# A fused patch-embedding, RWKV and mixture-of-experts layer: rows turned by TensorE in place of the DMA, with a new order table

## Chip, core and metric

One core of one Trainium2 chip. The metric is the device time of one execution, in microseconds. The kernel is written in raw Bass: every engine has its own instruction stream, and every dependence is a semaphore wait that stands in the code.

## The reference

64 images; of each, 256 windows of 20 x 20 x 3 become tokens of 192 channels, with a class token and 32 text tokens in all 289. The sequence goes through two residual steps, each behind a layer norm.

```python
h = tokens(x) @ proj_w.T ; h = concat(cls, h) + pos ; h = concat(h, txt)
h = h + attn(layernorm(h))      # k, v, r of x mixed with the row before; scan over 289 rows; r * wkv @ Wo
h = h + ffn(layernorm(h))       # softmax router, 4 of 16 experts out of 4 of 8 groups, and one shared expert
# expert: (silu(x @ Wu + bu) * (x @ Wg + bg)) @ Wd + bd, weighted and summed
```

## The kernel before

**Tiling.** Two images make a pair: 578 rows in 5 tiles of 128. 32 pairs run through lanes of work, one pair a lane and step: P (patch product of the pair that comes), F (`expand`, first norm, k, v, r), W (the scan, `proj`, second norm), S (logits of the router, shared expert), R and Q (routing and scattering of two pairs, every second step), T and U (table of a chunk of 4 pairs), then, eight steps and more behind, the blocks M and the combining C. Each step so works on several pairs.

**Blocks.** The rows of a chunk of 4 pairs are scattered into a DRAM region by expert (GpSimd, `expert_rows<-x_rows`, 20 indirect DMAs a pair). A chunk has NB = 52 blocks of 256 rows of one expert, 13 a step, 416 in all. For block n TensorE does up and gate (`block_up(n)`, 10 f16 matmuls of 256 columns), then down of block n-2 (`block_down`, a bias product and a f32 product for each half of 128 rows; a f32 product stands in the trace as two matmul records). ScalarE does `block_silu(n)` and the copy `block_out(n-2)`, VectorE `block_gate(n)`. SyncE loads rows three blocks ahead and stores results. At the end GpSimd takes four rows per token back (`taken<-expert_out`, 20 indirect DMAs a pair), and VectorE adds them (`mix0` to `mix3`).

**Turning.** A matmul needs the channels on partitions, the rows lie in rows. In three places a transposing DMA turns them: the block load (line 539: 256 x 384 f16 from DRAM into `xb`, four buffers), and for the first and second norm five tiles each (line 493: `x1_rows` or `x_rows` in SBUF into `turned1` or `turned2`). All three are issued by SyncE.

**Order.** Nothing decides at run time. `PE_PLAN`, `ACT_PLAN`, `DVE_PLAN`, `POOL_PLAN`, `SP_PLAN` give each piece of work a place in a step of UNITS = 34 units; a place below 0 or above 34 means the step before or after. `program()` sorts them and puts the 13 blocks of a step between them, evenly spaced, from `M_AT` on. Every engine works through its list in order, so a wait holds up all that stands behind it.

**PSUM.** `upgate` has two banks, `y_ps` two, `route_ps` one, and `lanes_ps` three, which the lanes' matmuls on TensorE use in turn: the use k waits until the reader of use k-3 (`READER`) is done. Line 1211 is `expand`, 1222 k, v, r, 1233 `proj`, 1243 logits, 1259 the shared expert's down.

```python
for _, _, lane, name, n in program(PE_PLAN, s, M_AT["PE"]):
    if lane == "M":
        experts[n] = block_up(n)
        if n >= 2:
            block_down(n - 2, experts.pop(n - 2))
```

Of the kernel before, what the change touches and what calls it, by code (L numbers as in the profile page):

```python
# [54 lines left out]
XLEAD, XBUF, YBUF, ABUF = 3, 4, 3, 3  # L55
# [44 lines left out]
PE_PLAN = {-0.94: "F.expand0", 2.98: "S.logits0 S.logits1", 7.79: "F.expand1", 9.13: "F.expand2",  # L100
            10.39: "P.patch0 P.patch1 P.patch2", 13.5: "W.proj0 S.up0", 15.18: "S.gate0", 15.61: "W.proj1 S.up1 S.gate1 W.proj2",
            18.97: "S.down0 S.down1", 21.26: "F.k0 F.k1 F.k2 R.rank F.r0", 24.28: "S.down2 F.r1", 27.65: "F.r2", 28.99: "F.v0",
            32.83: "F.v1 F.v2", 42.68: "T.which", 48.29: "T.bias"}
# [64 lines left out]
READER.update({f"expand{i}": ("dve", f"h1_{i}") for i in range(3)})  # L168
READER.update({f"{q}{g}": ("act", f"{q}{g}") for q in "kvr" for g in range(3)})
# [11 lines left out]
def program(plan, step, m_at):  # L181
# [27 lines left out]
STEPS = range(-2, LAST_STEP + 1)  # L209
# [7 lines left out]
def build_fusion(nc, pixels, txt, pos, cls_token, patch_w, wkvr, wo, gate_w, wu, wg, wd, swu, swg, swd, bu, bg,  # L217
                 bd, sbd, gate_b, gate_bias, params, onehot, ident16, before16, ones16, resets, fixed, shared_row, out):
    out_rows = out.rearrange("(n b) t c -> n (b t) c", b=2)
    with ExitStack() as ctx:  # L220
# [86 lines left out]
        xb = [sb(f"xb{i}", [128, 3, BLK], F16) for i in range(XBUF)]  # L307
# [15 lines left out]
        y_ps = ctx.enter_context(nc.psum_tensor("y_ps", [128, 2, 512], F32))  # L323
# [29 lines left out]
        turned1_in, turned2_in = sem("turned1_in"), sem("turned2_in")  # L353
# [1040 lines left out]
```

## Time and profile before

| | |
|---|---|
| median of 2 runs | 3035.41 us (3035.26 to 3035.56) |
| the profiled execution's own time | 3029.07 us |
| its span | 3026.6 us |
| mean granted TensorE clock | 0.882 |
| TensorE busy | 2407.3 us, 80% |
| VectorE | 1957.2 us, 65% |
| GpSimd | 1547.8 us, 51% |
| ScalarE | 1087.3 us, 36% |
| hardware DMA queue | 46.8% of 16 engines |

The profile is one execution. Busy times count instructions of an engine from start to end; matmuls overlap, so the distance from start to start says more of a matmul's price than its duration. PE is TensorE, PEld its weight loads, DVE VectorE, ACT ScalarE, POOL GpSimd, SPq the queue of SyncE. A releaser behind `<-` is what a waiting instruction got last.

### The profile page before, as it was taken

The numbers are of one execution on the slowest core, as the hardware profiler recorded it, in microseconds if no ns is written. First come the engines' busy times: TensorE is split into PE (matmuls) and PEld (weight loads), VectorE is DVE, ScalarE is ACT, GpSimd is POOL, SyncE is SP. The second block draws the span as 40 slices with busy tenths as digits, with TensorE's granted clock in tenths as the row PEclk, the third lists the DMA queues.
The fourth block names the chain that finished last, engine by engine and source line by source line (L and its number), as shares of the span: only waits on it lengthen the run. The fifth ranks groups of instructions, "written<-read, shape, count | busy, mean of one in ns | idle before, by whom it ended". The sixth has DMA issues, their size and how long they took to land. (4 is left out here: it accounts for less than half of the span.)

```text
span 3026.6 us, 53073 instructions
## 1 busy us (share of the span) xinstructions
PE 2407.3 (80%) x15480; PEld 1756.2 (58%) x15480; DVE 1957.2 (65%) x5154; ACT 1087.3 (36%) x2427; POOL 1547.8 (51%) x1553
## 2 busy tenths in 40 slices
PE   0677666999999999989898999899898978869800
PEld 0555555676766666666666666666666655546500
DVE  3367586767576868677785868686868776513322
ACT  1223333443444443434443444344343444223300
POOL 0011534333327574747475566657474747575555
PEclk9878778998999998989999899999999988779955
DMA  6211334565646685758676686658575866789932
GB/s 138 44 39 47 93 89 110 125 133 123 163 104 167 151 210 135 177 128 207 148 173 150 167 194 152 165 130 210 133 172 131 207 133 154 175 207 213 203 86 83
DMA packets 721499, 436.50 MB, mean 144 GB/s; under 512 B 502230, under 2 KB 694652, under 8 KB 715345
## 3 DMA queue, kind: packets, MB, share of 16 engines
q1 hardware_dynamic: 663889, 319.37, 46.8%
q0 software_dynamic: 57344, 113.75, 14.2%
q8 instruction: 146, 2.39, 0.3%
q14 instruction: 120, 0.98, 0.1%
HBM read 150.87 MB, written 193.90 MB: 114 GB/s over the span
## 5 line engine op out<-in xcount | busy, mean ns | idle before, releaser
L616 POOL DMA_INDIRECT expert_rows<-x_rows,slot_no x640 | 661.4, 1033 | 300.0 <-issue 184.4
L633 POOL DMA_INDIRECT taken<-expert_out,y_no x640 | 650.4, 1016 | 319.4 <-issue 179.4
L1311 PE MATMUL y_ps<-dn,act_out 128*128 x1664 | 529.7, 402 | 0.0
L1190 PE MATMUL lanes_ps<-patch,early_buf 120*93 120x192 f32 (+1 forms) x1920 | 340.3, 339 | 120.3 <-DMA early_buf<-in_pixels 98.5
L1190 PEld LDWEIGHTS lanes_ps<-patch,early_buf 120*93 120x93 f32 (+1 forms) x1920 | 319.8, 168 | 136.1 <-issue 100.0
L1143 DVE SCALAR_TENSOR_TENSOR acc<-taken,weight,acc 128x192 f32<-128x192 f32 (+1 forms) x640 | 223.3, 414 | 230.5 <-DMA taken<-expert_out,y_no 224.8
L752 ACT ACTIVATE y_sb<-y_ps 128x384 f32<-128x384 f32 x416 | 203.8, 490 | 393.4 <-PE y_ps L1311 273.8
L1222 PE MATMUL lanes_ps<-turned,kvr_Ah 128*128 128x289 f16 (+3 forms) x1536 | 304.0, 299 | 42.8 <-DMA turned<-x_rows 30.7
L1154 DVE SCALAR_TENSOR_TENSOR act_out<-upgate,bias_b,silu 128x256 f32<-128x256 f32 x416 | 193.1, 470 | 201.6 <-ACT silu L744 199.9
L1311 PEld LDWEIGHTS y_ps<-dn,act_out 128*128 128x128 f32 x1664 | 266.0, 201 | 85.3 <-issue 17.3
L744 ACT ACTIVATE silu<-upgate,bias_b 128x256 f32<-128x256 f32 x416 | 196.2, 472 | 294.6 <-PE upgate L1190 285.6
L591 POOL TENSOR_TENSOR rstd<-veps,half 128x5 f32<-128x5 f32 x64 | 78.8, 1231 | 423.5 <-DVE veps L894 422.6
L600 POOL TENSOR_TENSOR ev<-scan_buf,v 128x289 f32<-128x289 f32 x96 | 73.5, 765 | 428.4 <-ACT scan_buf L694 225.2
L1190 PE MATMUL upgate<-xb,up_Ah 128*128 128x256 f16 x832 | 176.3, 297 | 109.7 <-DVE act_out L1154 62.7
L1309 PE MATMUL y_ps<-bias,which 64*128 64x192 f16 x832 | 219.1, 263 | 0.0
L1222 PE MATMUL lanes_ps<-turned,kvr_Al 128*128 128x289 f16 (+3 forms) x768 | 213.7, 295 | 0.0
L1222 PE MATMUL lanes_ps<-turned,kvr_Bh 128*128 128x289 f16 (+3 forms) x768 | 213.3, 295 | 0.0
L1222 PE MATMUL lanes_ps<-turned,kvr_Bl 128*128 128x289 f16 (+3 forms) x768 | 213.2, 294 | 0.0
L1222 PEld LDWEIGHTS lanes_ps<-turned,kvr_Ah 128*128 128x128 f16 (+1 forms) x1536 | 145.0, 106 | 105.2 <-issue 59.0
L981 DVE TENSOR_TENSOR hs<-lanes_ps,hs 128x384 f32<-128x384 f32 (+1 forms) x96 | 47.0, 490 | 245.8 <-PE lanes_ps L1259 244.7
L1309 PEld LDWEIGHTS y_ps<-bias,which 64*128 64x128 f16 x832 | 77.8, 93 | 204.6 <-issue 202.3
L931 DVE RECIPROCAL mrun<-mrun 128x289 f32<-128x289 f32 x96 | 187.4, 1952 | 0.7
(225 smaller groups left out, 4966.4 us busy)
## 6 DMA issues: line engine op xcount, KB each, us to landing
expert_out<-y_sb SPq DMA_DIRECT2D x416, 192.0 KB
early_buf<-in_pixels SPq DMA_DIRECT2D x32, 1303.1 KB, 9.2
expert_rows<-expert_rows SPq DMA_DIRECT2D x128, 192.0 KB
token_sums<-hs SPq DMA_DIRECT2D x32, 480.0 KB, 3.4
acc<-token_sums SPq DMA_DIRECT2D x32, 480.0 KB, 4.3
out<-acc SPq DMA_DIRECT2D x32, 384.0 KB
expert_rows<-x_rows,slot_no POOLq DMA_INDIRECT x640
taken<-expert_out,y_no POOLq DMA_INDIRECT x640
```

The costliest lines, as they stand in the source:

```text
L591: pool.tensor_tensor(rstd[k][:, :], veps[k][:, :], half[:, :], ALU.pow).then_inc((pool_f, pool_w)[k], 1)
L616: pool.indirect_dma_start(out=x_dram[:, :], in_=x_rows[pair % XRING][0:rows, t, :], in_offset=None, out_offset=bass.IndirectOffsetOnAxis(a ...
L633: pool.indirect_dma_start(out=taken[j % TBUF][0:rows, t, :], out_offset=None, in_=y_dram[n // CP % Y_REGIONS][:, :], in_offset=bass.Indire ...
L744: act.activation(silu[m % 2][:, :], upgate[:, m % 2, 0, :], ACT.Silu, bias=bias_b[c % 2][:, 0, b:b + 1])\
L752: act.activation(y_sb[m % YBUF][:, :, :].rearrange("p k d -> p (k d)"), y_ps[:, m % 2, 0:2 * D], ACT.Copy)\
L931: dve.reciprocal(mrun[:, g, 1:SEQ + 1], mrun[:, g, 1:SEQ + 1]).then_inc(dve_w, 1)
L1143: dve.scalar_tensor_tensor(out=acc[0:rows, t, :], in0=taken[j % TBUF][0:rows, t, :], scalar=pick_of(weight, n, t, j)[0:rows], in1=acc[0:ro ...
L1154: dve.scalar_tensor_tensor(out=act_out[m % ABUF][:, :], in0=upgate[:, m % 2, 1, :], scalar=bias_b[c % 2][:, 1, b:b + 1], in1=silu[m % 2][: ...
L1190: mm = pe.matmul(dst, lhsT, rhs, start=(i == 0), stop=(i == len(terms) - 1))
L1222: mm = pe.matmul(out_ps[ps, k:SEQ], kvr_w[w][:, k, q, ws], turned1[:, i, cs], start=(k == 0 and m == 0), stop=(k == 1 and m == 4), skip_gr ...
L1309: pe.matmul(dst, which[c % 2][:, b:b + 1].to_broadcast([64, 128]), bias16[:, 2 * HID:2 * HID + D], start=(k == 0), stop=False, skip_group_ ...
L1311: mm = pe.matmul(dst, act_out[m % ABUF][:, k * 128:(k + 1) * 128], dn[:, e, :], start=False, stop=True, skip_group_check=True)
```

## The change

**Turning.** The three transposing DMAs go. Block rows are loaded plainly into `xr` (three buffers), TensorE transposes them in six pieces of 128 x 128 into one PSUM bank `xt_ps` (`block_turn(n+1)`, right behind `block_up(n)`), and ScalarE copies 768 columns at once into `xb` (two buffers, `block_x(n+1)`, right behind `block_silu(n)`). The norms' rows are transposed by `turn1_0` to `turn1_2` and `turn2_0` to `turn2_2` (2, 2 and 1 tiles, three pieces a tile) into the `lanes_ps` banks and copied by ScalarE (`turned1_0` and so on). The lanes' uses of the three banks rise from 27 to 33 a step.

**Down.** `y_ps` has one bank in place of two, since `xt_ps` takes one; so down of block n waits for the copy of block n-1. One bias product of 384 columns replaces two of 192.

**Order.** All five tables are new. The 13 evenly spaced blocks a step become 26 places in two steps (`M_TIMES`). The second scatter of a routing group (`Q.scatter1`) moves from the end of the even step to the end of the odd step behind it.

```diff
-XLEAD, XBUF, YBUF, ABUF = 3, 4, 3, 3
+XLEAD, XBUF, XT, YBUF, ABUF = 3, 3, 2, 3, 3
...
-M_AT = {"PE": 1.95, "ACT": 1.82, "DVE": 1.75, "SP": 2.9, "POOL": 0.3}
+M_AT = {"SP": 12.17, "POOL": 0.78, "ACT": 5.6, "DVE": 10.06, "PE": 7.99}
...
-POOL_PLAN = {-5.16: "Q.scatter1", 1.39: "W.shares0 W.shares1 W.shares2 C.take1", 7.05: "F.rstd1", 9: "W.rstd2 C.take2 C.take3",
-            37.62: "B.take0", 42.61: "R.scatter0"}
+POOL_PLAN = {8.066: "F.rstd1 W.shares0 C.take1", 16.643: "W.shares1 W.shares2 C.take2 C.take3 W.rstd2 Q.scatter1",
+            37.65: "R.scatter0", 48.937: "B.take0"}
...
-    for i in range(PER_STEP):
-        late, place = divmod(m_at + i, PER_STEP)
-        m = PER_STEP * (step - int(late) - M_LAG) + i
-        if 0 <= m < NB * CHUNKS:
-            out.append((UNITS * place / PER_STEP, 0, "M", "", m))
+    start = (step - M_LAG) * UNITS
+    for k in range(-2, 2):
+        for i, t in enumerate(M_TIMES):
+            m = ((step - M_LAG) // 2 + k) * len(M_TIMES) + i
+            place = (m // len(M_TIMES)) * 2 * UNITS + t + m_at - start
+            if 0 <= place < UNITS and 0 <= m < NB * CHUNKS:
+                out.append((place, 0, "M", "", m))
...
-                    for t in range(NT):
-                        src = x1_rows[:, t, :] if k == 1 else x_rows[n % XRING][:, t, :]
-                        sp.dma_start_transpose(dst[:, :, t * 128:(t + 1) * 128], src).then_inc(done, 16)
...
-                sp.dma_start_transpose(xb[m % XBUF][:, :, :], x_dram[bass.ds(row, BLK), :]).then_inc(xb_in[m % XBUF], 16)
+                sp.dma_start(xr[m % XBUF][:, :, :], x_dram[bass.ds(row, BLK), :].rearrange("(k p) d -> p k d", p=128)).then_inc(xb_in[m % XBUF], 16)
...
+            def block_x(m):
+                act.wait_ge(x_turned, m + 1)
+                if m >= XT:
+
+                    act.wait_ge(gate_ready, m - XT + 1)
+                act.activation(xb[m % XT][:, :, :], xt_ps[:, 0:3 * BLK].rearrange("p (c t) -> p c t", c=3), ACT.Copy).then_inc(x_copied, 1)
...
                     if lane == "M":
+                        if n == 0:
+                            block_x(0)
                         block_silu(n)
+                        if n + 1 < last:
+                            block_x(n + 1)
...
+                    for j, t in enumerate(ts):
+                        for c in range(3):
+                            mm = pe.transpose(out_ps.bitcast(F16)[:, c * w + j * 128:c * w + (j + 1) * 128],
+                                              rows[:, t, c * 128:(c + 1) * 128], id16[:, :])
...
-                pe.wait_ge(xb_in[m % XBUF], 16 * (m // XBUF + 1))
+                pe.wait_ge(x_copied, m + 1)
...
+            def block_turn(m):
+                pe.wait_ge(xb_in[m % XBUF], 16 * (m // XBUF + 1))
+                if m >= 1:
+
+                    pe.wait_ge(x_copied, m)
+                for k in range(BLK // 128):
+                    for i in range(3):
+                        mm = pe.transpose(xt_ps[:, i * BLK + k * 128:i * BLK + (k + 1) * 128], xr[m % XBUF][:, k, i * 128:(i + 1) * 128],
+                                          id16[:, :])
+                mm.then_inc(x_turned, 1)
...
-                if m >= 2:
-
-                    pe.wait_ge(y_moved, m - 1)
+                if m >= 1:
+
+                    pe.wait_ge(y_moved, m)
                 pe.wait_ge(gated, m + 1)
+                pe.matmul(y_ps[:, 0:2 * D].rearrange("p (k d) -> p k d", k=2), which[c % 2][:, b:b + 1].to_broadcast([64, 128]),
+                          bias16[:, 2 * HID:2 * HID + D].unsqueeze(1).to_broadcast([64, 2, D]), start=True, stop=False,
+                          skip_group_check=True)
                 for k in range(2):
-                    dst = y_ps[:, m % 2, k * D:(k + 1) * D]
-                    pe.matmul(dst, which[c % 2][:, b:b + 1].to_broadcast([64, 128]), bias16[:, 2 * HID:2 * HID + D],
-                              start=(k == 0), stop=False, skip_group_check=True)
+                    dst = y_ps[:, k * D:(k + 1) * D]
```

TensorE, the end of a block's gate and the down of the block two before, in the program before (`REGISTER_ALU` and `ISA` only set registers and wait):

```order
L1190 MATMUL upgate<-xb,gt_Bh 128x256
L1190 REGISTER_ALU
L1190 MATMUL upgate<-xb,gt_Bl 128x256
L1309 MATMUL y_ps<-bias,which 128x192
L1311 ISA
L1311 MATMUL y_ps<-dn,act_out 128x192
L1309 MATMUL y_ps<-bias,which 128x192
L1311 MATMUL y_ps<-dn,act_out 128x192
```

and now:

```order
L1206 MATMUL upgate<-xb,gt_Bh 128x256
L1206 REGISTER_ALU
L1206 MATMUL upgate<-xb,gt_Bl 128x256
L1338 MATMUL xt_ps<-id,xr 128x128 x6
L1348 MATMUL y_ps<-bias,which 128x384
L1353 ISA
L1353 MATMUL y_ps<-dn,act_out 128x192 x2
```

The six transposes of the next block stand between gate and down, and the two f32 products follow each other.

ScalarE at the end of the F lane's work, from a block on, before (`scan_buf<-k` are the four relus of the W lane, `scan_buf<-scan_buf x4` and `r<-r` its exps, `v` the copy that frees a bank for `expand0`):

```order
L744 ACTIVATE silu<-upgate,bias_b 128x256
L752 ACTIVATE y_sb<-y_ps 128x384
L694 ACT_TABLE_LOAD
L694 ACTIVATE scan_buf<-scan_buf 128x289 x4
L695 ACTIVATE r<-r 128x289
L684 ACTIVATE scan_buf<-k 128x289
L685 ACTIVATE scan_buf<-k 128x289
L686 ACTIVATE scan_buf<-k,wplusu 128x289
L687 ACTIVATE scan_buf<-k,minusc 128x289
L676 ACTIVATE v<-lanes_ps 128x289
L694 ACTIVATE scan_buf<-scan_buf 128x289 x4
```

and now, from the same four relus on:

```order
L678 ACTIVATE scan_buf<-k 128x289
L679 ACTIVATE scan_buf<-k 128x289
L680 ACTIVATE scan_buf<-k,wplusu 128x289
L681 ACTIVATE scan_buf<-k,minusc 128x289
L670 ACTIVATE r<-lanes_ps 128x289
L688 ACT_TABLE_LOAD
L688 ACTIVATE scan_buf<-scan_buf 128x289 x4
L689 ACTIVATE r<-r 128x289
L670 ACTIVATE v<-lanes_ps 128x289
L749 ACT_TABLE_LOAD
L749 ACTIVATE silu<-upgate,bias_b 128x256
L757 ACTIVATE xb<-xt_ps 128x768
```

The exps of one group alone stand ahead of the first v copy; the next four relus and a block follow it.

GpSimd near the start of an odd step, before (`x20` is one pair's scatter; the rstd ahead of it is the first norm's, the one behind it the second's):

```order
L633 DMA taken<-expert_out,y_no 128x192 x4
L633 DMA taken<-expert_out,y_no 66x192
L591 TENSOR_TENSOR rstd<-veps,half 128x5
L616 DMA expert_rows<-x_rows,slot_no 82432x384 x20
L591 TENSOR_TENSOR rstd<-veps,half 128x5
L633 DMA taken<-expert_out,y_no 128x192 x4
L633 DMA taken<-expert_out,y_no 66x192
```

and now:

```order
L627 DMA taken<-expert_out,y_no 66x192
L585 TENSOR_TENSOR rstd<-veps,half 128x5
L610 DMA expert_rows<-x_rows,slot_no 82432x384 x20
L585 TENSOR_TENSOR rstd<-veps,half 128x5
L594 TENSOR_TENSOR ev<-scan_buf,v 128x289
L595 TENSOR_TENSOR k<-scan_buf,v 128x289
L627 DMA taken<-expert_out,y_no 128x192 x4
L627 DMA taken<-expert_out,y_no 66x192
```

The scatter now stands ahead of the first norm's rstd, which is the row behind it.

## Rows read from the trace of the kernel before

**Rows 1.** Stretch, length, busy PE, PEld, DVE, ACT, POOL, clock, DMA share, GB/s
```profile
0.00:509.20 509.20, 299.51 (x1844) 231.97 (x1845) 302.31 (x753) 134.21 (x314) 130.16 (x146) 0.84 0.32 78
509.20:2357.10 1847.90, 1677.34 (x11085) 1235.32 (x11082) 1355.10 (x3596) 779.36 (x1741) 1008.83 (x992) 0.93 0.67 156
...
2717.90:2866.00 148.10, 139.31 (x834) 93.13 (x835) 51.73 (x133) 49.82 (x104) 78.17 (x82) 0.94 0.94 209
```

**Rows 2.** SyncE's issue of the pixel load: duration ns, first and last start
```profile
L462 SPq DMA_DIRECT2D early_buf<-in_pixels x24: 618/624/1131, 509.2 to 2357.1; - x24
```

**Rows 3.** Waits of TensorE, 1000 to 2200 us: total, times, longest
```profile
PE lanes_ps L1211 <- ACT v L676: 37.6, 15, 3.6
PE upgate L1190 <- DVE act_out L1154: 32.8, 13, 5.8
PE lanes_ps L1233 <- DVE y_lo L863: 28.1, 14, 2.9
PE upgate L1190 <- DMA xb<-expert_rows: 6.8, 7, 1.9
```

**Rows 4.** ScalarE in order of time: start, us, operation, [idle before <- releaser]
```profile
1285.41 0.44 ACT L684 ACTIVATE scan_buf<-k 128x289 f32<-128x289 f32 x1
...
1286.94 0.39 ACT L676 ACTIVATE r<-lanes_ps 128x289 f32<-128x289 f32 x1
...
1289.28 1.28 ACT L694 ACT_TABLE_LOAD   x1
...
1293.78 0.39 ACT L676 ACTIVATE v<-lanes_ps 128x289 f32<-128x289 f32 x1
```

**Rows 5.** TensorE in order of time, the first matmul of expand0
```profile
1294.22 0.26 PE L1211 MATMUL lanes_ps<-y_hi,sel 93*128 93x192 f16 x1 [2.13 <-ACT v L676]
```

**Rows 6.** TensorE, the end of a block's up and gate, and its down
```profile
1283.19 0.27 PE L1190 MATMUL upgate<-xb,gt_Bh 128*128 128x256 f16 x1
1283.30 0.27 PE L1190 MATMUL upgate<-xb,gt_Bl 128*128 128x256 f16 x1
1283.51 0.25 PE L1309 MATMUL y_ps<-bias,which 64*128 64x192 f16 x1
1283.69 0.59 PE L1311 MATMUL y_ps<-dn,act_out 128*128 x2
...
1284.40 0.59 PE L1311 MATMUL y_ps<-dn,act_out 128*128 x2
1284.83 0.41 PE L1222 MATMUL lanes_ps<-turned,kvr_Ah 128*128 128x289 f16 x2
```

**Rows 7.** TensorE, matmuls of 16 columns of the router's logits
```profile
1225.87 0.17 PE L1243 MATMUL lanes_ps<-gw_Al,turned 128*128 128x16 f16 x1
...
1225.92 0.17 PE L1243 MATMUL lanes_ps<-gw_Bl,turned 128*128 128x16 f16 x1
```

**Rows 8.** TensorE, two f32 products of proj in a row
```profile
2556.84 0.49 PE L1233 MATMUL lanes_ps<-wo_A,ev 128*128 128x192 f32 x2
2557.17 0.49 PE L1233 MATMUL lanes_ps<-wo_B,o_B 128*128 128x192 f32 x2
```

**Rows 9.** ScalarE, a copy of 640 columns
```profile
1282.12 0.74 ACT L708 ACTIVATE x_rows<-xn 128x640 f16<-128x640 f32 x1 [1.34 <-DVE xn L901]
```

**Rows 10.** All engines, one block with no lane work beside it
```profile
2728.34 0.38 PE L1190 MATMUL upgate<-xb,up_Ah 128*128 128x256 f16 x2
...
2729.63 0.47 ACT L744 ACTIVATE silu<-upgate,bias_b 128x256 f32<-128x256 f32 x1 [0.60 <-PE upgate L1190]
...
2730.85 0.38 PE L1190 MATMUL upgate<-xb,up_Ah 128*128 128x256 f16 x2
```

**Rows 11.** GpSimd, the first scatters of the last pairs
```profile
2636.97 1.03 POOL L616 DMA_INDIRECT expert_rows<-x_rows,slot_no  x1 [0.37 <-DVE slot_no L1070]
2638.31 0.97 POOL L616 DMA_INDIRECT expert_rows<-x_rows,slot_no  x1 [0.31 <-issue]
```

**Rows 12.** Waits of TensorE, 120 to 500 us
```profile
PE lanes_ps L1222 <- DMA turned<-x_rows: 30.7, 7, 12.0
```

More of the change, by code:

```diff
@@ L94 @@
 SELECTED = selected()
-M_AT = {"PE": 1.95, "ACT": 1.82, "DVE": 1.75, "SP": 2.9, "POOL": 0.3}
+M_TIMES = [5.9, 8.22, 9.13, 13.1, 14.75, 16.44, 20.17, 23.17, 26.16, 30.73, 32.21, 33.5, 35.21, 38.86, 40.96, 47.37, 48.03, 53.29, 54.91, 57.44, 59.29, 65.6, 66.42, 67.73, 72.44, 73.48]
+M_AT = {"SP": 12.17, "POOL": 0.78, "ACT": 5.6, "DVE": 10.06, "PE": 7.99}
 LANES = {"P": 2, "F": 1, "W": 0, "S": -1, "C": -C_LAG, "B": 1 - C_LAG, "Z": -1 - C_LAG}
[L100 to L103, printed above, removed]
@@ L113 @@
-POOL_PLAN = {-5.16: "Q.scatter1", 1.39: "W.shares0 W.shares1 W.shares2 C.take1", 7.05: "F.rstd1", 9: "W.rstd2 C.take2 C.take3",
-            37.62: "B.take0", 42.61: "R.scatter0"}
-SP_PLAN = {-1.5: "S.turn2", 3.12: "U.tails0", 6.46: "Z.store", 8.16: "U.tails1", 12.37: "U.tails2 C.load", 19.34: "F.turn1",
-            21.24: "U.tails3", 24.12: "P.txt S.store", 33.45: "P.pixels", 38.46: "T.spread"}
+PE_PLAN = {-11.143: "S.turn2_0", -8.248: "S.turn2_1 S.turn2_2", -5.762: "S.logits0 S.logits1", -1.981: "F.expand0",
[3 rows of a table added]
+            31.608: "F.v2", 35.352: "T.which", 41.85: "T.bias"}
@@ L168 @@
 READER.update({f"expand{i}": ("dve", f"h1_{i}") for i in range(3)})
+READER.update({f"turn{k}_{g}": ("act", f"turned{k}_{g}") for k in (1, 2) for g in range(3)})
 READER.update({f"{q}{g}": ("act", f"{q}{g}") for q in "kvr" for g in range(3)})
@@ L200, in program @@
                 out.append((st_, k, lane, name, step_ // CP - 1))
[L201 to L205 removed]
+    start = (step - M_LAG) * UNITS
[5 more added lines that the diff above has]
+                out.append((place, 0, "M", "", m))
     return sorted(out)
[L209 removed]
+STEPS = range(-4, LAST_STEP + 3)
 def at(order, name, n):
@@ L305, in build_fusion @@
         bias_b = [sb(f"bias_b{p}", [128, 2, NB]) for p in range(2)]
-        xb = [sb(f"xb{i}", [128, 3, BLK], F16) for i in range(XBUF)]
+        xr = [sb(f"xr{i}", [128, BLK // 128, XROW], F16) for i in range(XBUF)]
+        xb = [sb(f"xb{i}", [128, 3, BLK], F16) for i in range(XT)]
         silu = [sb(f"silu{i}", [128, BLK]) for i in range(2)]
@@ L695, in step @@
                     act.activation(kvr["r"][:, g, :], kvr["r"][:, g, :], ACT.Exp, scale=-1.0).then_inc(act_w, 1)
+                if name[:6] == "turned":
+                    k, g = int(name[6]), int(name[8])
+                    ts = TILE_GROUPS[g]
+                    w = 128 * len(ts)
+                    dst, mine, lane_, last = ((turned1, act_f, "F", "v2"), (turned2, act_s, "S", "gate1"))[k - 1]
+                    act.wait_ge((pe_f, pe_s)[k - 1], at(PE[lane_], f"turn{k}_{g}", n))
+                    if later and g == 0:
+                        act.wait_ge((pe_f, pe_s)[k - 1], at(PE[lane_], last, n - 1))
+                    act.activation(dst[:, :, ts[0] * 128:ts[0] * 128 + w],
+                                   bank(f"turn{k}_{g}").bitcast(F16)[:, 0:3 * w].rearrange("p (c t) -> p c t", c=3), ACT.Copy).then_inc(mine, 1)
                 if name[:5] == "xhigh":
@@ L1289, in block_up @@
                 e = expert_of(m)
-                x5 = [xb[m % XBUF][:, i, :] for i in (0, 1, 0, 2, 2)]
-                pe.wait_ge(xb_in[m % XBUF], 16 * (m // XBUF + 1))
+                x5 = [xb[m % XT][:, i, :] for i in (0, 1, 0, 2, 2)]
+                pe.wait_ge(x_copied, m + 1)
                 if m >= 2:
@@ L1319, in _ @@
                     if lane == "M":
+                        if n == 0:
+                            block_turn(0)
                         experts[n] = block_up(n)
+                        if n + 1 < last:
+                            block_turn(n + 1)
                         if n >= 2:
```

48 lines of the change are left out of this document (24 added, 24 removed), and 15 rows, old and new, of tables (ACT_PLAN, DVE_PLAN, PE_PLAN).

## The prediction

> **What bounds the kernel now.** I read the busy table in long stretches first. Between 509.2 and 2357.1 us TensorE is busy 1677.34 of 1847.90 us (91%), VectorE 1355.10 (73%), GpSimd 1008.83 (55%), ScalarE 779.36 (42%), the DMA engines 67% [rows 1]. The pixel load is issued once a step, 24 times from 509.2 to 2357.1 us, so 23 steps take 1847.9 us: 80.3 us each [rows 2]. In such a step TensorE idles 170.6/23 = 7.4 us, and its granted clock is 0.93: of its two levels, 1.2 and 2.4 GHz, the lower holds for about 14% of the time, which costs at most 0.07 x 80.3 = 5.6 us.
>
> Next the waits of TensorE, from 1000 to 2200 us (15 steps). Four carry nearly all: `expand0` for ScalarE's copy of v, 37.6 us (2.5 a step); the block's up product for VectorE's gate product act_out, 32.8 (2.2); `proj0` for y_lo, 28.1 (1.9); the up product for the block's DMA, 6.8 (0.45) [rows 3]. One case of the first shows its kind. After its block copy ScalarE does four relus (1285.41 to 1286.94), the r copy, a block, an exp table load, five exps, four more relus, and only then copies v0 at 1293.78; TensorE, ready 2.13 us before, starts `expand0` at 1294.22 [rows 4, 5]. Nobody is short of time there: the order is wrong. So TensorE bounds the steady part, by its work and by waits in a fixed order, and the DMA turns are hardly on its path.
>
> **The price of TensorE's turns.** Each block gets 6 transposes and each layer norm 15, so a step gets 13 x 6 + 30 = 108. The trace has none. What matters where they stand in a row is the distance from start to start. For 128 x 128 f16 weights and 256 columns it is 0.11 us (1283.19 to 1283.30) [rows 6], for 16 columns 0.025 us (1225.87 to 1225.92 in two) [rows 7]. 128 columns lie between: 0.42 ns a column gives 0.055 us, and I take that. 108 x 0.055 = 5.9 us a step; bounds 2.7 and 11.9.
>
> The lone duration in the same rows is longer, 0.17 us for 16 columns and 0.27 for 256 [rows 6, 7]. The Trainium skill, page "TensorE: Matmul & The Clock Gate", section "Part 4: PE-mode transpose", speaks against this change: it gives about 275 ns for a 128 x 128 transpose inside a kernel and says that the faster clock does not come on for them. By 0.275 us the 108 would be an estimated 29.7 us a step. No run here shows a transpose yet.
>
> **What TensorE saves.** Down for a block is two halves, each bias then product: it starts at 1283.51, and what follows starts at 1284.83, 1.32 us in all [rows 6]. Now one bias product of 384 columns stands ahead of both. From bias to product is 0.18 us; 192 columns more add 0.08; a f32 product followed by another takes 0.33 (2556.84 to 2557.17) [rows 8]; the last, 0.43 (1284.40 to 1284.83) [rows 6]. Sum 1.02, so 0.30 saved, 3.9 us a step; bounds 1.0 (only the product's own 80 ns go) and 4.5. Net on TensorE: 5.9 - 3.9 = +2.0 us a step, bounds -1.8 and +10.9.
>
> **ScalarE.** 13 copies of 768 columns and, for the norms, four of 768 and two of 384 are new. A copy of 640 columns takes 0.74 us [rows 9]. By the column that makes 0.89 for 768, and with a fixed part as in silu's 0.47 for 256 [rows 10] 0.83: I take 0.86, and 0.5 for 384. 13 x 0.86 + 4 x 0.86 + 2 x 0.5 = 15.6 us a step. ScalarE rises from 779.36/23 = 33.9 to 49.5 of 80 us. Hidden, if the copy is ready before the next up product. One block's copy is made during the block before it, so lane work between two blocks covers it; where blocks stand alone nothing does. There the chain is: up starts; silu starts 1.29 us later (2728.34 to 2729.63) and takes 0.36 of ScalarE; the copy, 0.80; 0.1 for the release: 2.55 to 2.65 us, against 2.51 between blocks now [rows 10]. I take +0.14 for each of the last 52.
>
> **DMA and SyncE.** 23 transposing issues a step go or become plain ones. Of this only the 0.45 us of late blocks [rows 3] lies on TensorE's path, and I leave it in the idling that stays. The single y bank makes down(n-2) wait for the copy of block n-3, which lies a whole block back: nothing, unless ScalarE is late.
>
> **What the new order does to the waits.** Walk the same place in the new order. TensorE, from a block's end: logits (25 x 0.025 = 0.6 us), r2 (20 matmuls of 289 columns at 0.42 ns a column, 2.4), v0 and v1 (10 each, 1.2 and 1.2), a block (2.5), v2 (2.4), then `expand0`: 10.3 us. ScalarE from its block copy: four relus 1.5 (1285.41 to 1286.94), r 0.4, table load and exps 3.0 (the 4.5 from 1289.28 to 1293.78, less four relus) [rows 4], v0 0.3: 5.2 us, because the second four relus and a block now stand behind v0. The 2.5 us go. `proj0` stood one block behind the patches; `up0` in its place has one more block (2.5 us) ahead of it, against waits of 2.0: they go mostly. The pairs of blocks with nothing between them, around the logits, are gone from steady steps; their 2.2 us go mostly. New ones come. Both scatters now fall near the odd step: 20 issues at 0.97 + 0.31 = 1.28 us [rows 11] stand ahead of rstd1 there, 26 us, and slots is done late in the even step; I find rstd1 some 5 us late, 2.3 us of it covered by the division on VectorE, so perhaps 3 us every second step reach TensorE. The take after it is late for mix0 by about as much. With jitter I leave 4.0 us of idling where 7.6 stand: -3.6. Fewer pauses also mean fewer falls of the clock: -1.5 of the 5.6 (bounds +7 and -4).
>
> **The ends.** Until 509 us steps take 64 to 69 us with TensorE far from full; it waits 30.7 us there for the DMA turn of the first norm, 7 times [rows 12]. Half of it should come back, the rest turning into the next wait: -15 (bounds 0 and -31). At the end, the slots of the last pairs are ready at 2636.97 [rows 11], and GpSimd then does 40 scatters and the takes of ten pairs, so nothing but its own chain and the last 52 blocks counts, which fill the 148.1 us from 2717.90 [rows 1]. The second scatter now stands behind the takes of pair 22, and the take of pair 23 behind it. I get the last 52 blocks some 15 us later, 8 us of it given back because three more blocks are left for after that point; 52 x 0.14 = 7 on top: about +14 (bounds -10 and +40).
>
> **Sum.** A steady step: +2.0 - 3.6 - 1.5 = -3.1 us; 24 such steps: -74. With -15 and +14: -75. The profiled execution took 3029.1 (span 3026.6); it becomes 2954. The median shown, 3035.4, is 6.3 us above it, so about 2960.
>
> **Rivals.**
> A. *The order gives nothing back.* The stalls move instead of going, only the work is added: 24 x 2.0 = +48, with the ends +47: 3082. For it: the old order was laid out by the same kind of table, and idles 7.4 us. Against it: the walk above finds the old wait to within 0.5 us and no such one in the new order. Between this and the forecast, with half of the stalls gone, lies 3020.
> B. *The round trip through ScalarE, slower.* Up of block n+1 now needs a copy that ScalarE makes after silu of block n; before, it needed only silu and gate of n-1. Three times a step ScalarE sits in an exp section (table load, exps and relus from 1289.28 on in [rows 4]), and a block that comes up in it waits. At 2.5 us each, 3 a step, it costs +7.5; with the -3.1 that is +4.4 x 24 = +106, and 0.3 us more a block in the last 52: about 3155. It decides from the point where ScalarE's section behind a block is longer than TensorE's lane work there. Against it: in the walked place TensorE has 4.5 us and more between those blocks.
> C. *Transposes don't behave as matmuls of 128 columns.* (i) If the clock falls as where TensorE idles more, to the 0.84 of the first 509 us [rows 1], a step gains 0.09 x 80 = 7.2 us: -3.1 + 1.5 + 7.2 = +5.6, so 3175. (ii) If each costs its lone time, between 0.17 and 0.27 us, say 0.22: 108 x 0.165 = 17.8 more a step, over all 32 steps +570, so 3500 and more. The page cited above claims both; the rows show neither, only that f16 matmuls overlap.
>
> **Chances.** Forecast 0.57 (its own range 2890 to 2985); A and what lies between 0.27 (3000 to 3090); B 0.10; C 0.06. About 2% (61 us) is what a measurement of this kernel can tell from no change. Under 2975 is faster: 0.57; A's cases are within: 0.27; B and C are slower: 0.16. The range for 8 in 10 leaves out B and C but for its edge, and a case where the stalls and the clock loss go nearly whole: 2870 to 3100.
>
> **What would show it.** Right: pixel loads 76 to 78 us apart in the steady part; transposes at about 0.055 us from start to start; bias-to-next 1.0 us for a block's down; no wait of `expand0` for v; TensorE's idling under 5 us a step; granted clock 0.93 or more; waits of VectorE's xn for rstd in every second step. Wrong: `upgate` waiting for the copy into xb by more than 2 us a step (B), a clock under 0.9 or transposes over 0.1 us apart (C), steps of 80 us or more with other waits of the same total (A), or an end after the last table that is over 40 us longer.

## The result

The changed kernel takes 2870.55 us (median of 2 runs, 2869.18 to 2871.92) in place of 3035.41: a ratio of 0.946, 95% interval 0.942 to 0.950. That is 165 us faster; 75 were forecast. The profiled execution has a span of 2866.8 us.

The stretches of the kernel after, columns as in [rows 1]: length, busy PE, PEld, DVE, ACT, POOL, granted clock, DMA share, GB/s. The last row is the stretch of the last 52 blocks.

```profile
0.00:528.20 528.20, 328.53 (x2198) 258.87 (x2199) 347.30 (x840) 174.09 (x386) 134.44 (x153) 0.85 0.26 67
528.20:2167.10 1638.90, 1569.13 (x12721) 1288.31 (x12718) 1297.04 (x3400) 1035.71 (x2087) 976.48 (x968) 0.98 0.55 158
1000.00:2200.00 1200.00, 1150.24 (x9333) 943.62 (x9334) 973.79 (x2569) 759.17 (x1531) 784.30 (x771) 0.98 0.58 166
2570.50:2720.70 150.20, 140.51 (x1086) 105.87 (x1086) 51.51 (x135) 86.44 (x155) 80.86 (x82) 0.97 0.69 204
```

The issue of the pixel load, once a step, to set beside [rows 2]:

```profile
L471 SPq DMA_DIRECT2D early_buf<-in_pixels x23: 502/509/1176, 528.2 to 2167.1; - x23
```

22 steps take 2167.1 - 528.2 = 1638.9 us: 74.5 each, where 80.3 stood. Over 24 steps that is 139 of the 165 us. From 1000 to 2200 us TensorE is idle 49.8 us (1200 less 1150.24), 3.1 a step, and its granted clock is 0.98; before, 0.93. The lower clock level holds for 44.4 of these 1200 us; before, for 163.8. The last 52 blocks take 150.2 us at a clock of 0.97, where they took 148.1 at 0.94.

The waits of TensorE from 1000 to 2200 us, to set beside [rows 3] (total, times, longest):

```profile
PE lanes_ps L1206 <- DVE y_lo L879: 32.3, 8, 4.8
PE upgate L1206 <- issue: 11.3, 28, 0.6
PE upgate L1206 <- DVE act_out L1170: 3.5, 8, 0.6
```

None of the old waits is left but a rest for act_out. The wait of `expand0` for v and that of `proj0` for y_lo are gone. A new one takes 8 x 4.0 us, once in two steps. The `issue` row is larger than before too (3.5 us in 14 pauses): TensorE stands still ahead of a block's up, and the profile shows nothing that it waits for. 20 of the 28 pauses stand behind the last transpose of a norm and 8 behind the logits; with the norms turned by DMA (e3 and e6 below) there is no such row. Its cause isn't shown.

Here is one of the eight waits on TensorE:

```profile
1628.69 0.92 PE L1353 MATMUL y_ps<-dn,act_out 128*128 x4
1633.11 0.66 PE L1206 MATMUL lanes_ps<-turned,up_Ah 128*128 128x289 f16 x2 [3.50 <-DVE y_lo L879]
1633.57 0.45 PE L1206 MATMUL lanes_ps<-turned,up_Al 128*128 128x289 f16 x1
1633.81 0.45 PE L1206 MATMUL lanes_ps<-turned,up_Bh 128*128 128x289 f16 x1
```

The shared expert's first up product waits 3.50 us, for the reader of its PSUM bank. That reader, y_lo, stands on VectorE behind xn, a block's gate and a reciprocal, and xn is late because of rstd, which is made from veps:

```profile
1620.93 0.17 DVE L910 TENSOR_SCALAR veps<-mv 128x5 f32<-128x5 f32 x1
1627.86 2.71 DVE L917 TENSOR_SCALAR xn<-hs,mv,rstd 128x192 f32<-128x192 f32 x5 [4.55 <-POOL rstd L585]
```

```profile
1625.66 0.93 POOL L610 DMA_INDIRECT expert_rows<-x_rows,slot_no  x1 [0.30 <-issue]
1626.61 1.22 POOL L585 TENSOR_TENSOR rstd<-veps,half 128x5 f32<-128x5 f32 x1
```

rstd stands on GpSimd directly behind the 20 scatters. Read on in the rows of TensorE: after the wait two products of 289 columns start 0.24 us apart (1633.57, 1633.81), twice the 0.12 us that they take elsewhere. From 1633.0 to 1635.5 us the granted clock is 0.50. Between 1000 and 2200 us there are eight stretches at the lower level, and each begins during one of these eight waits or just behind it. So a wait is paid twice: once as a pause, once as a stretch at the lower of the two clock levels.

One block, with a piece of the shared expert behind it, to set beside [rows 6]:

```profile
1737.57 0.27 PE L1206 MATMUL upgate<-xb,gt_Bl 128*128 128x256 f16 x1
1737.68 0.50 PE L1338 MATMUL xt_ps<-id,xr 128*128 128x128 f16 x6
1738.11 0.33 PE L1348 MATMUL y_ps<-bias,which 64*128 64x384 f16 x1
1738.38 0.92 PE L1353 MATMUL y_ps<-dn,act_out 128*128 x4
1739.22 0.27 PE L1287 MATMUL lanes_ps<-bias,shared_one 64*66 64x192 f16 x1
```

Six transposes stand in 0.43 us. In a row they start 0.056 us apart, those of the norms too; the rest of the 0.43 is the switch to the bias product, which was there before. From the last gate product to the bias it is 0.205 us before (median), 0.540 now: six transposes add 0.335 us, 0.056 each. The down takes 1.11 us from bias (1738.11) to what follows (1739.22); the median over the stretch, with nothing waited for, is 1.02, where 1.32 stood [rows 6].

A block of the last 52, to set beside [rows 10]; 2.61 us to the next, where 2.51 stood:

```profile
2640.79 0.39 PE L1206 MATMUL upgate<-xb,up_Ah 128*128 128x256 f16 x2
...
2643.40 0.39 PE L1206 MATMUL upgate<-xb,up_Ah 128*128 128x256 f16 x2
```

The largest waits from 120 to 500 us, to set beside [rows 12]: the 30.7 us for the DMA turn are gone; waits for y_lo (18.9 us before) and for the rows of the norm took their place.

```profile
PE lanes_ps L1206 <- DVE y_lo L879: 45.0, 5, 14.8
PE lanes_ps L1252 <- DVE x_rows L970: 28.9, 7, 7.1
```

### The profile page after: what moved, and what is told of

It is laid out like the page before. It is cut to its first block and busy times, and to the rows that moved or that the text cites. A ratio compares the mean times of both kernels' runs of the same rounds, so it can differ in the third digit from the quotient of the medians.

```text
span 2866.8 us, 60879 instructions
## 1 busy us (share of the span) xinstructions
PE 2367.8 (83%) x18520; PEld 1909.1 (67%) x18520; DVE 1977.7 (69%) x5154; ACT 1507.6 (53%) x3033; POOL 1543.8 (54%) x1553
## 5 line engine op out<-in xcount | busy, mean ns | idle before, releaser
L1206 PE MATMUL lanes_ps<-patch,early_buf 120*93 120x192 f32 (+1 forms) x1920 | 326.6, 329 | 85.3 <-DMA early_buf<-in_pixels 84.3
L1353 PE MATMUL y_ps<-dn,act_out 128*128 x1664 | 386.7, 355 | 0.0
L1159 DVE SCALAR_TENSOR_TENSOR acc<-taken,weight,acc 128x192 f32<-128x192 f32 (+1 forms) x640 | 232.9, 429 | 222.8 <-DMA taken<-expert_out,y_no 222.1
L1206 PEld LDWEIGHTS lanes_ps<-patch,early_buf 120*93 120x93 f32 (+1 forms) x1920 | 308.8, 162 | 92.4 <-issue 77.5
L757 ACT ACTIVATE xb<-xt_ps 128x768 f16<-128x768 f16 x416 | 334.4, 804 | 31.1 <-PE xt_ps L1338 28.4
L1338 PE MATMUL xt_ps<-id,xr 128*128 128x128 f16 x2496 | 213.8, 223 | 20.1 <-DMA xr<-expert_rows 20.1
L1206 PE MATMUL upgate<-xb,up_Ah 128*128 128x256 f16 x832 | 166.1, 282 | 71.8 <-DVE act_out L1170 36.8
L917 DVE TENSOR_SCALAR xn<-hs,mv,rstd 128x192 f32<-128x192 f32 (+1 forms) x320 | 145.4, 519 | 83.8 <-POOL rstd L585 83.8
L1338 PEld LDWEIGHTS xt_ps<-id,xr 128*128 128x128 f16 x2496 | 178.8, 100 | 34.2 <-DMA xr<-expert_rows 22.9
```

The lines of the kernel that those rows point to most:

```text
L757: act.activation(xb[m % XT][:, :, :], xt_ps[:, 0:3 * BLK].rearrange("p (c t) -> p c t", c=3), ACT.Copy).then_inc(x_copied, 1)
L1159: dve.scalar_tensor_tensor(out=acc[0:rows, t, :], in0=taken[j % TBUF][0:rows, t, :], scalar=pick_of(weight, n, t, j)[0:rows], in1=acc[0:ro ...
L1206: mm = pe.matmul(dst, lhsT, rhs, start=(i == 0), stop=(i == len(terms) - 1))
L1338: mm = pe.transpose(xt_ps[:, i * BLK + k * 128:i * BLK + (k + 1) * 128], xr[m % XBUF][:, k, i * 128:(i + 1) * 128], id16[:, :])
L1353: mm = pe.matmul(dst, act_out[m % ABUF][:, k * 128:(k + 1) * 128], dn[:, e, :], start=False, stop=True, skip_group_check=True)
```

## The experiments

All are timed beside the kernel before. Ratios are to it, with 95% intervals; the kernel after is 0.946. A time in us is the median. The kernel before took 3024 to 3033 us beside them and 3035 beside the kernel after, so a difference of medians from two experiments is good to some 10 us. A length of a step is the mean distance of the pixel loads, as in [rows 2]. Each expectation names a theory and a rival.

**e1, e2: the down's bias, alone.**

```diff
-                pe.matmul(y_ps[:, 0:2 * D].rearrange("p (k d) -> p k d", k=2), which..., bias16..., start=True, ...)
                 for k in range(2):
+                    pe.matmul(dst, which[c % 2][:, b:b + 1].to_broadcast([64, 128]), bias16[:, 2 * HID:2 * HID + D], start=(k == 0), ...)
```

e1 does this in the kernel after, e2 the reverse in the kernel before.

> The kernel after, with the bias of a block's down made as two products of 192 columns again, all else as it is. The traces put the saving of the one product at 0.40 us a block (1.34 us before, 0.95 after). Theory 'down' (the forecast's term was too small: 3.9 us a step, not 5.1, and all of it lies on TensorE's path): 416 x 0.4 = 166 us less what hides in waits, so 120 to 170 us slower than the kernel after, 2990 to 3040. Rival 'order' (the time came from waits and clock, and the down product was worth the forecast's 0.30 or less): 30 to 100 us slower, 2900 to 2970.

> The kernel before, with one bias product of 384 columns for a block's down in place of two of 192, two banks of y_ps as before, all else as it is. Theory 'down': 13 x 0.40 = 5.2 us a step over 24 steps and the last blocks: 100 to 150 us faster than 3035, 2885 to 2935. Rival 'order': the old order turns a good part into its waits: 20 to 80 us faster, 2955 to 3015, and expand0's wait for the copy of v grows over its 37.6 us.

e1: 2922.7 us, ratio 0.964 (0.962 to 0.966), 52 us over the kernel after. e2: 2994.2, ratio 0.986 (0.984 to 0.989), 41 us under the kernel before. The 0.40 us a block in the expectations was too much: from the bias to what follows, where nothing is waited for, the median is 1.02 us after and 1.32 in e1, so 0.30, as forecast, or 3.9 us a step. The steps of e1 are 76.6 us, only 2.1 longer. TensorE in e1:

```profile
1000.00:2200.00 1200.00, 1169.07 (x9283) 929.74 (x9281) 948.41 (x2500) 740.21 (x1496) 763.92 (x751) 1.00 0.57 161
```

```profile
PE lanes_ps L1238 <- DVE hs L997: 8.9, 4, 2.8
PE lanes_ps L1206 <- DVE y_lo L879: 8.6, 8, 1.4
```

The clock is 1.00 and the y_lo waits fall from 32.3 to 8.6 us. So the kernel after is not bound by TensorE's work alone: more work is paid in part out of the wait for GpSimd, and out of the low clock behind it. Of the 3.9 us of work, 1.1 come from less idling (3.1 to 2.0 us a step) and 0.8 from the clock (see "The clock" below for how that is counted): 2.0 are left, against 2.1 measured. In e2 it goes the other way: the old order's waits grow, act_out from 32.8 to 49.7, idling from 7.7 to 10.3 us a step, and the step, with 3.9 us less work, gets only 1.3 us shorter (79.0):

```profile
PE upgate L1190 <- DVE act_out L1154: 49.7, 16, 6.3
PE lanes_ps L1211 <- ACT v L676: 40.2, 15, 4.4
...
PE upgate L1190 <- DMA xb<-expert_rows: 21.4, 9, 4.8
```

Theory 'down' falls; both times lie in the rival's ranges.

**e3, e6: the new order without the turns on TensorE.** All three turns are made by transposing DMA, with one y bank and one bias product as in the kernel after; in e6 SyncE's places for the norms are later:

```diff
-SP_PLAN = {-9.0: "S.turn2", 2.011: "Z.store", ..., 9.464: "F.turn1 P.txt U.tails1", ...
+SP_PLAN = {-5.5: "S.turn2", 2.011: "Z.store", ..., 9.464: "P.txt U.tails1", 13.3: "F.turn1", ...
```

> The kernel after with its new order and its one bias product, but all three turns made by transposing DMAs again (blocks straight into four xb, norms by SyncE), no transposes and no turn copies. Theory 'order': TensorE loses 78 x 0.072 + 30 x 0.057 = 7.3 us of work a step, part of which becomes waits; the time is 0 to 120 us under the kernel after, 2750 to 2870. Rival 'turning' (the transposing DMAs held TensorE up or the chip's other transfers back in a way that the waits did not show): slower than after, 2900 to 3000.

> The kernel with the new order and all turns by DMA, with SyncE's two turn places moved later (first norm 9.46 to 13.3 units, second -9 to -5.5), so that SyncE stands less in front of them. Theory 'SyncE's queue': of the 167 us that up waits for its block (26 waits of 6.4 us) most goes; what comes is the wait for the turned rows; 3000 to 3090 in place of 3161. Rival (the transposing DMAs are slow by themselves): still over 3120, the waits for expert_rows stay near 150 us.

e3: 3161.0, ratio 1.045 (1.040 to 1.050). e6: 2961.2, ratio 0.977 (0.975 to 0.978). Both expectations for e3 were wrong: it is slower than the kernel before. SyncE, whose line 499 issues the norms' turns, and TensorE in e3:

```profile
SPq L499 <- DVE mrun L913: 184.7, 13, 17.6
SPq L499 <- DVE x_rows L960: 157.0, 14, 17.2
```

```profile
PE upgate L1196 <- DMA xb<-expert_rows: 181.8, 28, 12.1
```

SyncE stands in front of the norm turns and the block loads behind them come late. With later places that goes, but the rows turned by DMA are then late themselves:

```profile
PE lanes_ps L1249 <- DMA turned<-x_rows: 89.8, 16, 10.4
PE upgate L1196 <- DVE act_out L1160: 34.4, 17, 3.3
```

The logits wait 5.6 us a step. A turn by DMA needs a place on SyncE that is late enough for the loads behind it and early enough for the logits; neither of the two places tried was both. The expectation for e6 had the cause, and was too slow (3000 to 3090).

**e5: norms on TensorE, block rows by DMA**, so no `block_turn`, no `block_x`, four `xb`.

```diff
-                sp.dma_start(xr[m % XBUF][:, :, :], x_dram[bass.ds(row, BLK), :].rearrange(...))...
+                sp.dma_start_transpose(xb[m % XBUF][:, :, :], x_dram[bass.ds(row, BLK), :])...
```

> The kernel after, its order and its norms turned by TensorE kept, but the block rows loaded by transposing DMAs straight into four xb again (no block transposes, no copy of 768 columns). Theory 'norms' (what the order needs is that the norm rows turn without SyncE; in the program with all turns by DMA SyncE stood 353 us of 1200 in front of those two places and block loads came late): TensorE loses 78 x 0.072 = 5.6 us a step of work, of which, as with the bias product, some 40% shows: 2 us a step, so 2800 to 2860. Rival 'DMA' (it is the transposing loads of blocks themselves that come late): upgate waits for expert_rows by over 3 us a step and the time is 2900 to 3050.

2834.5, ratio 0.935 (0.933 to 0.936), as expected: 36 us faster than the kernel after. TensorE's largest waits, none of them for a block's rows:

```profile
PE lanes_ps L1192 <- DVE y_lo L865: 43.7, 8, 5.8
PE upgate L1192 <- DVE act_out L1156: 21.0, 8, 2.7
```

So of the two turns one gains and one costs: from e6 the norms' turn brings 127 us, from e5 the blocks' turn takes 36 back. The 127 are against the better of two places tried for the DMA turns, so a third place could make them fewer.

**e8: every block transposed twice** (`for k in [0, 1, 0, 1]`), 78 transposes a step more.

> The kernel after, with each block's six transposes done twice (12 on TensorE, the same copy). 78 more a step. Theory 'they are like matmuls of 128 columns': 0.055 to 0.07 us each, 4.3 to 5.5 us a step of work; with the share that showed for the bias product (2.1 of 4.8 us) 2 to 3 us a step, the whole 0.1 to 0.2 us a block in the last 52 on top: 2920 to 2960, granted clock 0.98 to 1.00 in the steady part. Rival C of the forecast: 0.17 us and more each, or the clock falls as they do not count as work: 13 us a step and more, over 3100, clock under 0.93.

2921.2, ratio 0.964 (0.962 to 0.966), 51 us more, as expected. From the last gate product to the bias it is now 0.875 us, where 0.540 stood: again 0.335 us a block more, 4.4 a step; the steps are 76.6 us, 2.1 longer. The granted clock:

```profile
1000.00:2200.00 1200.00, 1172.90 (x10281) 981.40 (x10281) 947.17 (x2498) 759.09 (x1496) 768.39 (x750) 1.00 0.56 161
```

The Trainium skill, page "TensorE: Matmul & The Clock Gate", section "Part 4: PE-mode transpose", has 275 ns each in a kernel and no faster clock for them. This case's traces differ, for f16 and with matmuls between the rows of transposes: the lone duration is 0.219 us, in a row they start 0.056 us apart, and the clock is 1.00 with 12 of them in each block. Rival C is out.

**e4, e12, e14, e15: the turns under the old tables.** e4: all turns on TensorE. e12: norms only, block rows by DMA. e14: as e12, with two y banks and the third piece of the first turn behind the shared down. e15: as e14, and

```diff
-PE_PLAN = {-0.94: "F.expand0", 0.2: "S.turn2_0 S.turn2_1 S.turn2_2", 2.98: ...
+PE_PLAN = {0.1: "S.turn2_0 S.turn2_1 S.turn2_2", 0.15: "F.expand0", 2.98: ...
```

> The kernel after with the five tables and the even blocks of before; the turns on TensorE and ScalarE are put in at the nearest place at which they don't lock up, the one bias product stays. Theory 'order': the waits of before stay (7.4 us a step idle, clock 0.93) and TensorE's work is 7.3 - 5.1 = 2.2 us a step more: 3035 + 50 = 3085, from 3040 to 3150. Rival 'turning': the gain is there without the new order, under 2950.

> The old tables and even blocks, norms turned by TensorE, block rows by transposing DMAs, one bias product. It stands between the old program with one bias product (2994) and the old order with all turns on TensorE (3209). Theory 'rival B under the old order' (of the 215 us between them most is the round trip of block rows through ScalarE: 57.0 us of waits in 14 steps and 5.6 us of work a step): 3010 to 3070. Rival 'the norm turns are what hurts there': 3120 and more.

> The old tables with norms turned by TensorE and block rows by transposing DMAs (3127), with two y banks and the third piece of the first norm's turn moved behind the shared expert's down, where it need not wait for h of the projection. It asks whether the norm turns lose under the old tables by where I put them. Theory 'placing': the 27.1 us for y_sb and most of the 44.9 us for hs (in 14 steps) go, 5 us a step: 2980 to 3030, about the 2994 of the old program with one bias product. Rival 'the old tables have no place for them': 3080 and more.

> As the old tables with norms on TensorE, block rows by DMA and two y banks (3100), with expand0 moved behind the second norm's turn, so that the third piece of that turn takes its PSUM bank from v2 and not from expand0, whose reader stands on VectorE behind mix3 (one such wait took 8.0 us). Theory 'placing': most of the 62.8 us of waits for hs and the 39.0 us for v go, 5 to 7 us a step: 2930 to 3010, level with or under the 2994 of norms by DMA. Rival 'the old tables have no place for them': 3060 and more.

e4: 3208.7, ratio 1.057 (1.054 to 1.060). e12: 3127.1, 1.035 (1.032 to 1.038). e14: 3100.3, 1.024 (1.020 to 1.029). e15: 3015.8, 0.996 (0.994 to 0.999). Waits in e4, and in e14:

```profile
PE upgate L1203 <- ACT xb L754: 57.0, 13, 5.3
PE lanes_ps L1224 <- ACT v L667: 35.0, 14, 3.4
```

```profile
PE lanes_ps L1235 <- DVE hs L879: 62.8, 11, 9.9
PE lanes_ps L1210 <- ACT v L664: 39.0, 14, 4.4
```

All four are slower than expected: e4 by 59 us past its range, e15 by 6; e12 and e14 fell in their rivals' ranges. e4 shows the wait of rival B: with even blocks and the old order the up product waits 57.0 us for the copy into `xb`, once a step, 4.4 us each. It was real, but the new tables don't have it: not one such wait is in the kernel after. It isn't the larger part of what e4 loses, though: from e2 to e12, the norms' turn and one y bank in place of two, it is 133 us; from e12 to e4, the blocks' turn, 82.

e14 and e15 show what the norms' turns cost there: they are six more uses of a ring of three PSUM banks. In e14 the third piece of the second turn took `expand0`'s bank, whose reader stands behind mix3 on VectorE; moving `expand0` behind the turn took the 62.8 us for hs away and brought 85 us. The wait for v stayed (42.1 us in e15), now ahead of the turn. With the places found so far the norms' turn stands 22 us behind the DMA under the old order (3016 to e2's 2994; 31 by the ratios). Whether better places exist there wasn't tried further, so this comparison isn't a bound.

**e11: even blocks in the kernel after.**

```diff
-M_TIMES = [5.9, 8.22, 9.13, 13.1, 14.75, 16.44, ...]
+M_TIMES = [5.9 + i * UNITS / 13 for i in range(26)]
```

> The kernel after, with the 26 block places of two steps spaced evenly (34/13 units apart, on every engine), tables else as they are. Theory 'pace': the uneven places are what puts TensorE's long lane pieces beside ScalarE's exp sections, so that the copy of block rows is ready; even blocks bring waits of up for the copy into xb, 2 to 6 us a step: 2920 to 3020. Rival 'the tables alone do it': within 30 us of 2870.

3010.7, ratio 0.994 (0.992 to 0.996): 140 us slower than the kernel after, steps 80.4 us. The size was expected, the place not: nothing waits for the copy into `xb`.

```profile
PE lanes_ps L1252 <- DVE x_rows L970: 38.4, 15, 2.6
PE lanes_ps L1238 <- DVE hs L896: 25.4, 8, 3.3
PE upgate L1206 <- issue: 21.8, 44, 1.2
PE lanes_ps L1227 <- ACT v L670: 17.9, 15, 1.2
```

The lanes wait, each a little, and `expand0`'s wait for v is back. With even blocks the whole change brings only 0.6%. The tables aren't worthless without `M_TIMES`, though: e4 and e11 have the same turns, the same bias product and even blocks, and differ in the tables and in where the blocks begin, 3209 to 3011. So with all turns on TensorE the tables bring 198 us and the uneven places another 140. `M_TIMES` under the old tables wasn't run, nor the move of `Q.scatter1` alone.

**e7, e9: the wait of every second step.** e7 cuts the 20 scatters, 12 as they stand and 8 behind rstd. e9 makes them start earlier:

```diff
-            17.403: "W.proj0 W.proj1 W.proj2 F.r0 F.r1 S.down1", 21.416: "S.down2 R.rank", ...
+            17.403: "W.proj0 W.proj1 W.proj2 R.rank F.r0 F.r1 S.down1", 21.416: "S.down2", ...
...
-            18.322: "W.var2 S.acc1", 19.453: "W.norm2 S.acc2", 24.022: "W.xlow2", 26.197: "R.slots", 29.483: ...
+            18.322: "W.var2 R.slots S.acc1", 19.453: "W.norm2 S.acc2", 24.022: "W.xlow2", 29.483: ...
```

> The kernel after, with the scatter of 20 DMAs in the odd step cut in two: 12 where it stands, 8 behind the first norm's rstd. Theory 'two-step wait': patch products wait 32.3 us in 15 steps for y_lo, behind xn and rstd, all in odd steps; that goes and, as TensorE is otherwise at work, shows as 1 to 2 us a step: 15 to 50 us faster than the kernel after, 2820 to 2855. Rival: the 8 DMAs behind rstd delay the take and mix0, or the clock gives way as TensorE idles elsewhere: within 10 us of 2870.

> The kernel after, with the slot computation of a routing group (rank on TensorE, slots on VectorE) moved ahead, from behind the second norm and two blocks to right behind var2, so that the scatter of the odd step starts some 7 to 9 us earlier and nothing is put behind rstd. Theory 'two-step wait': the odd step's rstd is no longer late, the 32.3 us for y_lo go, neither take nor mix0 is later (as they were with the scatter cut in two): steps 1 to 2 us shorter, 2820 to 2850. Rival 'TensorE is full and gives the time back through its clock or another wait': within 10 us of 2870.

e7: 2904.2, ratio 0.958 (0.956 to 0.960), 34 us slower than the kernel after, outside both ranges. The rival had named what happens: y_lo is on time, but the take stands behind the 8 DMAs, mix0 waits for it, and behind mix0 stands the reader of a PSUM bank. VectorE, then TensorE:

```profile
DVE acc L1161 <- DMA taken<-expert_out,y_no: 89.4, 16, 10.0
```

```profile
PE lanes_ps L1240 <- DVE hs L999: 52.0, 8, 7.6
```

In the kernel after, that wait of acc for taken rows is 17.4 us. e9: 2782.7, ratio 0.920 (0.917 to 0.923), 88 us faster than the kernel after (78 by the ratios), more than the 20 to 50 expected.

```profile
1000.00:2200.00 1200.00, 1177.52 (x9674) 970.49 (x9673) 1009.20 (x2651) 784.37 (x1579) 813.76 (x808) 1.00 0.60 172
```

```profile
PE upgate L1206 <- issue: 15.9, 38, 0.8
PE upgate L1206 <- DVE act_out L1170: 3.1, 8, 0.7
```

The y_lo wait is gone and the clock is 1.00: no stretch at the lower level is left between 1000 and 2200 us. rstd now waits for VectorE and not the other way round:

```profile
1567.88 0.98 POOL L610 DMA_INDIRECT expert_rows<-x_rows,slot_no  x1 [0.30 <-issue]
1573.73 1.57 POOL L585 TENSOR_TENSOR rstd<-veps,half 128x5 f32<-128x5 f32 x1 [4.87 <-DVE veps L910]
```

In the kernel after, rstd stood 5.5 us behind veps (1621.10 to 1626.61); here GpSimd is 4.87 us early, so against veps the scatter ends some 10 us earlier. The wait was 32.3 us in 16 steps, 2.0 a step; the step is 71.7 us, 2.8 shorter. The trace takes the 2.8 apart: idling falls from 3.1 to 1.3 us a step, and the 1.1 us that the low clock cost are gone. The expectation counted no clock.

**e10, e13: both together.** e10 is e5 with e9's move. e13 also gives the free PSUM bank back to `y_ps`.

> The same move of rank and slots in the program with block rows by transposing DMA and norms by TensorE (2834). There TensorE has 3.8 us a step of work less and waits 43.7 us in 15 steps for y_lo. Theory 'two-step wait': 2 to 3 us a step, 2765 to 2800. Rival: the act_out waits (21.0 us) and others take over, 2815 to 2840.

> The program with block rows by transposing DMAs and early slots (2742), with the PSUM bank that the block transposes do not need given back to y_ps: two banks, so that down of block n waits for the copy of block n-2. Theory 'nothing waits there': only 4.6 us in 15 steps waited for y_sb, so within 15 us of 2742. Rival 'hidden behind the records' (the single bank paces down): 20 to 60 us faster, 2680 to 2720.

e10: 2741.6, ratio 0.907 (0.904 to 0.910), again faster than expected. e13: 2735.9, 0.904 (0.901 to 0.907), within the 15 us that its theory gave; the two intervals overlap, so the single y bank costs nothing that these runs show. e13 is the fastest measured: 135 us under the kernel after. Its largest remaining waits:

```profile
PE upgate L1192 <- DVE act_out L1156: 23.6, 10, 2.7
...
PE lanes_ps L1238 <- DVE x_rows L956: 15.3, 16, 7.3
```

## Why the forecast had the direction and half the size

The forecast has two times: the 2960 that it gave, and a range of 2870 to 3100, whose lower end it kept for "a case where the stalls and the clock loss go nearly whole". 2870.55 lies at that end, and something near that case is what came.

**The transposes' price: right.** 0.055 us was forecast, 0.056 measured: 108 of them are 6.0 us a step in place of 5.9.

**The down: right.** 1.02 us was forecast and is the median. So the net work of TensorE is +2.1 us a step, where +2.0 was forecast. But e1 and e8 show that such work counts for about half in this kernel: 3.9 and 4.4 us a step of it each made the step 2.1 us longer. The forecast counted it in full, and let idling and clock fall by amounts of their own.

**The waits.** Idling went from 7.7 us a step (115.2 us in 1200) to 3.1; the forecast left 4.0. The named waits for v and y_lo went as walked through, and the wait for rstd in every second step came, 4.0 us where 3 were forecast.

**The clock: the term that failed.** The forecast had "Fewer pauses also mean fewer falls of the clock: -1.5 of the 5.6". Its 5.6 was an upper bound, and the fall was mis-sized. In the stretches at the lower level TensorE was busy for 147.4 us before, 35.5 after (1000 to 2200 us). At twice the speed the same work would take half, so by this estimate the low clock cost 73.7 and 17.8 us, 4.9 and 1.1 a step: -3.8, where -1.5 was forecast. With +2.1 of work and -4.6 of idling the sum is -6.3, against -5.8 measured and -3.1 forecast; 0.5 stay unexplained. Over 24 steps the clock's 2.3 us make 55 us and the idling's 1.0 make 24, less 2 for the transposes and 12 unexplained: 65 of the 90 us by which the forecast was off. The forecast let the clock's loss fall by a quarter while it let the idling fall by a half. Measured, they fell by 78% and 60%: the eight falls of the clock in the kernel after stand at its eight long waits (1633.11 above), and in e9, where these waits are gone, the falls are gone too.

**The ends.** Until the end of the ramp the forecast was -15. The slots of the third routing group come at 553.9 us in place of 575.3: -21. From the last slots (2636.5 before, 2471.3 after) to the end of the span it is 390.1 and 395.5 us: +5 in place of +14. Of that, the last 52 blocks start 18 us later behind the slots (15 were forecast) and take 2 more (7 forecast), and what stands behind them is 15 us shorter (8 were forecast). The block's step without lanes is +0.10 us in place of +0.14. The ends so make 15 of the 90 us. Another 5 are the difference of the medians from the profiled executions, from which the forecast started, and 5 are left, as the steady part is somewhat longer than 24 steps.

**What the forecast had no term for.** It said that the DMA turns are hardly on TensorE's path. That held for the old order alone. Under the new one they are: e6 against e5 is 127 us. Turning on TensorE was worth its work because it took SyncE's queue, with the block loads in it, out of the way between norm and use: the 89.8 us of waits for turned rows in e6 are gone in e5. One path through the experiments is 3035, one bias product 2994 (e2), new order 2961 (e6, which also has one y bank), norms turned by TensorE 2835 (e5), blocks too 2871 (after). Another is 3035, all turns and one bias product under the old order 3209 (e4), new tables 3011 (e11), uneven blocks 2871. Under the old order the norms' turn cost 22 us at the best places tried (e2, e15), under the new one it brought 127. The gain is of turns and order together and can't be split into two sums; what each is worth depends on whether the other is there.

**The rivals.** A (the order gives nothing) fell: 3082 or 3020 against 2871. B (the round trip) isn't in the kernel after and showed only under the old order, in e4. C fell with e8; by its own terms it comes to 3168, not 3175 (3035 + 24 x 5.6 - 1), which changes nothing.

## What to carry to other kernels

On an in-order engine at over 90% busy, price a wait with the slow clock behind it, and price added work by what the next wait would have taken anyway: here a microsecond of waiting cost about 1.4 (e9) and a microsecond of work about 0.5 (e1, e8). Price an instruction by what it adds between its neighbours, not by dividing a stretch that has a switch in it: the six transposes take 0.43 us to the next product, but add only 0.335. Before cutting or delaying work that blocks a queue, look for what makes it start late: the scatters cut in two cost 34 us, started 10 us earlier they brought 88. Try a change of several parts in halves: under the new order the norms' turn on TensorE was worth having, the blocks' turn was not.

## What the runs showed that was not expected

A transpose of 128 x 128 in f16 has a lone duration of 0.219 us and starts 0.056 us behind the last in a row; with 186 of them a step among the matmuls the granted clock was 1.00 (e8). Waits of TensorE of 3.5 to 4.8 us each had a stretch at the lower level beside them; behind seven of the eight, products of 289 columns start 0.24 us apart in place of 0.12, and behind the eighth (1334.46) the fall comes about 1 us later. ScalarE copied 768 columns in 0.80 us, 0.06 less than was estimated.
